# A two-layer decoder kernel: stacked keys of the cross attentions made by the PE, queries and keys swapped, and three steps of the latent attention reordered

## The chip, the cores and the metric

The kernel runs on one core of one Trainium2 chip. The metric is the device time of one execution in microseconds: 1824.03 us before the change, the median of 3 runs (1823.71 to 1827.64). The profiled execution took 1824.85 us; its span, from the first to the last instruction, is 1823.1 us. A profile names the engines PE (matmul; PEld its weight loads), DVE (vector), ACT (scalar), POOL (GpSimd) and SP (which here only issues transfers).

## The reference

Input x is 2 sequences of 1024 tokens with 256 channels; a context has 2 x 154 tokens. Six layers follow each other, each as `x = layernorm(x + layer(x))`:

```
latent attention   kv = (x @ w_kv_down) @ w_kv_up; q = x @ w_q; 16 heads of 64, causal softmax; y @ w_out
cross attention 0  q = x Wq + bq; k, v = ctx Wk + bk, ctx Wv + bv; 16 heads of 16, mask (bool), softmax; @ Wo + bo
FFN with products of tokens as extra weights
gated linear attention
cross attention 1  as 0, but Wq, Wk, Wv are one 16 x 16 matrix per head, no bias on q, k, v; mask (int32)
experts            8 experts, top 2, capacity 640
```

The change touches the latent attention and both cross attentions. Everything is float32; products of queries and keys are made as sums of a high part (rounded to the PE's fast format, fp32r) and a low part, the rest.

## The kernel before

Each layer is a function that writes out the program of each engine by hand, with semaphores between them: no scheduler orders anything. An engine's instructions run in the order in which they are written, and a wait holds all that is behind it on that engine. Between two layers stands `layer_norm`, whose engines start together and end together; within it SP loads the weights of cross attention 0 (`core.start_loads(sp, 1)`), which `CrossWeights` (line 854) declares. All other layers' weights are loaded by `core.start_loads(sp)` within cross attention 0, after the first `shift_rows`.

**Start.** `constants_and_loads` (line 121) issues x_chan, x transposed, in 4 transfers of 512 KB. Then the block of `latent_attention` opens: ACT issues w_down (128 KB), w_k, w_q, w_v (lines 656 to 659), PE makes the latent keys and values with w_down (L503), ACT copies them (L662), and from then on ACT also waits for POOL's setup of 13 steps (line 432 on).

**Latent attention.** 8 pairs of heads, for each 2 sequences (halves): a half has 12 steps s (`HS`). In a step PE makes the scores of step s + 2 for two heads (L588, L589, L591), ACT their exponentials (L692), POOL adds these up by key (L471), and at every odd step PE multiplies two steps' exponentials with the values (L605, 128 x 64 weights, one head in columns 0 to 63, the other in 64 to 127). Between scores and values PE fits side uses: projections for the next half (L512, L515, L519), rough scores whose maxima DVE takes (L531, L534), transposes of maxima to rows (L563), and two sums (L540) of POOL's adds over the partitions: `ones` is [128, 32], so each head's sum fills 32 columns. `side(half, s, last)` (line 244) lists them in the order in which every engine takes them: sum 0 at s = 2, sum 1 at s = 10, ahead of the others of the step. Side uses share a ring of 4 PSUM banks, freed in that order. DVE copies the sums (L796), SP compacts them (L375), DVE inverts (L802), SP spreads the inverse through DRAM (L380, L384), POOL scales y (L476). At the end (tail) PE projects the output in 8 groups of two halves (L641); ACT and DVE split y into high (L727) and low (L825); the last sum is taken by PE after group 0 and copied by DVE (L836) ahead of the low parts of group 1.

**Cross attention.** The scores need stacks. A stacked query (`qs`, L1066) has for each of the two heads of a pair 64 partitions: high, low, high part (16 each), a row of shifts (minus the maximum) and zeros. A stacked key (`ks`, L1052) has high, high, low, and ones (L1057), block-diagonal over the two heads, so one matmul gives both heads' scores with all three products. Both stacks are filled by transfers of 16 partitions, since an engine cannot move data across partitions at will. Prologue, in the order of `PROLOGUE` (line 974), which PE, ACT and DVE all follow over a ring of 3 banks:

1. keys 0, 1 (PE L1148, ACT high L1260 or L1257, DVE low L1308 or L1305), then SP issues 28 transfers of stacks and ones, after DVE's memset of `ks` (L1348);
2. queries 0 of the first 512 tokens; PE, ACT and DVE wait here for all 28 transfers. DVE before that makes the masks (L1353) and after it copies the keys beyond 128 (L1360);
3. values of the context (L1153, L1156), DVE copies L1318, L1316;
4. queries 1 of the next 512 tokens, each half once the stack 0 of that half is loaded;
5. 32 maxima of rough scores (PE L1161, L1163, DVE L1322), their transposes to rows (L1168, L1327), and `shift_rows`, two transfers (L1077), for which the first scores wait (L1194, L1196).

SP issues 12 transfers for queries 0 and 12 for queries 1 (6 a half), POOL clears `qs` in one memset (L1103), fills constants (9 steps of `setup`) and adds the output bias to x (L1127). Then the main part runs: 4 groups of 512 queries with 20 steps each.

Of the kernel before, what the change touches and what calls it, by code (L numbers as in the profile page):

```python
# [13 lines left out]
P = 128  # L14
# [52 lines left out]
class Core:  # L67


    def __init__(self, nc, stack):  # L70
# [25 lines left out]
        self.x_loaded = self.sem("x_and_context_loaded")  # L96
        self.weights = {}
# [22 lines left out]
def constants_and_loads(core, d):  # L120

    nc = core.nc
    with ExitStack() as st:
# [4 lines left out]
        def _(sp):  # L128
            for g, loaded in enumerate(core.xT_loaded):
                cols = slice(g * BANK, (g + 1) * BANK)  # L130
                sp.dma_start(core.xT[:, :, cols], d["x_chan"].rearrange("(k p) n -> p k n", p=P)[:, :, cols]).then_inc(loaded, 16)
# [88 lines left out]
def latent_attention(core, d):  # L220
# [58 lines left out]
    with ExitStack() as st:  # L279
# [6 lines left out]
        w_down = sb("w_down", [P, KT, RANK])  # L286
# [13 lines left out]
        ones = sb("ones", [P, SUMS])  # L300
# [3 lines left out]
        sums = sb("sums", [2 * SUMS, S])  # L304
# [15 lines left out]
        wd_loaded, lat_done, lat_copied = sem("wd_loaded"), sem("lat_done"), sem("lat_copied")  # L320
# [26 lines left out]
        def _(sp):  # L347
# [23 lines left out]
            def compact_sums(n, done):  # L371

                sp.wait_ge(n_free, n + 1)
                for h in range(2):
                    sp.dma_start(compact[h * SUMS:(h + 1) * SUMS, :], sums[h * SUMS:h * SUMS + 1, :]).then_inc(sums_loaded, 16)  # L375
# [55 lines left out]
        def _(pool):  # L431
# [13 lines left out]
            def add(i, half, s, first, last):  # L445
# [7 lines left out]
                if j == 1 and not (first and half == 0):  # L453
                    if g == 1:
                        h0, i0 = (half - 1, i) if half > 0 else (B - 1, i - 1)
                        at = AT_LAST if last and half > 0 else AT
                        pool.wait_ge(n_free, NPRO + NB * i0 + at[h0, 10, ("sum", 1)] + 1)
                    else:
                        at = AT_LAST if last else AT
                        pool.wait_ge(n_free, NPRO + NB * i + at[half, 2, ("sum", 0)] + 1)  # L460
# [37 lines left out]
        def _(pe):  # L498
            pe.wait_ge(wd_loaded, 16)
# [119 lines left out]
            def pair(i, first, last):  # L619
# [26 lines left out]
            for g in range(TG):  # L646
# [3 lines left out]
                if g == 0:  # L650
                    wait(pe, n_free, END - NR + 1)
                    sum_of(0, side_bank(NPRO + len(AT_LAST)), ADDS * B * PAIRS).then_inc(n_done, 1)

        @block.scalar
        def _(act):
            act.dma_start(w_down[:, :, :], d["L0_attn_w_kv_down"].rearrange("(k p) n -> p k n", p=P)).then_inc(wd_loaded, 16)
# [85 lines left out]
        def _(dve):  # L742
# [31 lines left out]
            def side_use(i, half, use, at, n, made, first):  # L774
# [15 lines left out]
                elif first and half == 0 and use[1] == 0:  # L790
                    nc.vector.tensor_copy(sums[:, 0:P], bank[0:2 * SUMS, 0:P]).then_inc(n_free, 1)
# [1485 lines left out]
```

## Time and profile before

| part | us |
|---|---|
| latent attention, start to its last matmul | 0 to 663 |
| cross attention 0, start to first scores | 676.6 to 744.9 |
| cross attention 1, start to first scores | 1300.5 to 1365.7 |
| span | 1823.1 |
| the profiled execution | 1824.85 |
| median of 3 runs | 1824.03 |

A group of rows below says which view it is from. In rows of a timeline the columns are: start, duration (of the first start to the last end where xN are merged), engine, line, operation, outputs <- inputs, shape, count, and in brackets the idle time of that engine before, with what ended it. Matmul durations include the time in which results drain, so the distance between two starts, not the duration, is what a pass takes. A float32 matmul shows as two passes.

### The profile page before, as it was taken

What the parts mean: (1) busy time and instruction counts of PE and PEld (TensorE: products, weight loads), DVE (VectorE), ACT (ScalarE), POOL (GpSimd) and SP (SyncE); (2) the same over time, 40 slices, a digit from 0 to 9 for tenths busy, and PEclk for the clock granted to TensorE, in tenths of its full rate; (3) what the DMA queues carried; (4) which work ended last, traced back from release to release, by engine and by line L of the source; (5) the groups of instructions that cost most, each with busy time, mean ns of one, the idle gap of its engine ahead of it and who ended that gap; (6) DMA issues with size and microseconds to landing.
All of it is one profiled execution on the core that took longest, in us unless ns stands there. A gap on an engine that the chain in (4) does not pass through costs nothing. (4 is left out here: it accounts for less than half of the span.)

```text
span 1823.1 us, 21071 instructions
## 1 busy us (share of the span) xinstructions
PE 1481.9 (81%) x6785; PEld 871.3 (48%) x6785; DVE 906.1 (50%) x1730; ACT 538.2 (30%) x983; POOL 594.5 (33%) x568
## 2 busy tenths in 40 slices
PE   6999999999999874899799887768359994099950
PEld 3555555555555662444456632224334544077740
DVE  4655565555554562555451369992645544021125
ACT  2444444454444320234332140004104341012200
POOL 3556665665566423000020105552500000600025
PEclk9999999999999896999899998788779997599985
DMA  3232122122212314521000000000252201224313
GB/s 85 64 87 50 44 55 51 42 47 53 51 37 71 116 45 74 134 37 19 1 1 0 1 0 0 0 1 0 91 75 37 37 1 53 102 94 145 109 58 109
DMA packets 77541, 94.69 MB, mean 52 GB/s; under 512 B 15570, under 2 KB 55075, under 8 KB 77219
## 3 DMA queue, kind: packets, MB, share of 16 engines
q1 hardware_dynamic: 73698, 85.05, 19.2%
q0 software_dynamic: 3072, 8.39, 1.5%
q8 instruction: 38, 0.62, 0.1%
q10 hardware_dynamic: 704, 0.39, 0.1%
q14 instruction: 29, 0.23, 0.1%
HBM read 44.95 MB, written 16.91 MB: 34 GB/s over the span
## 5 line engine op out<-in xcount | busy, mean ns | idle before, releaser
L692 ACT ACTIVATE x_tok<-mla_banks 128x512 f32<-128x512 f32 (+3 forms) x384 | 177.8, 490 | 303.8 <-PE mla_banks L591 161.5
L471 POOL TENSOR_TENSOR mla_sums_by_key<-mla_sums_by_key,x_tok 128x512 f32<-128x512 f32 (+3 forms) x256 | 227.7, 917 | 86.9 <-ACT x_tok L692 85.5
L180 POOL TENSOR_TENSOR ln_rstd<-ln_var_eps,minus_half 128x16 f32<-128x16 f32 x6 | 17.5, 2919 | 555.5 <-DVE ln_var_eps L171 555.5
L765 DVE TENSOR_REDUCE mla_part_max<-mla_banks 128x1 f32<-128x512 f32 (+3 forms) x256 | 133.8, 578 | 62.4 <-PE mla_banks L534 32.3
L588 PE MATMUL mla_banks<-mla_q_split,mla_k_high 128*128 128x512 f32 (+3 forms) x384 | 159.0, 415 | 0.0
L605 PE MATMUL mla_banks<-x_tok,mla_v_tok 128*64 128x512 f32 (+3 forms) x768 | 145.0, 498 | 0.6 <-ACT mla_y_chan L699 0.6
L589 PE MATMUL mla_banks<-mla_q_and_shift,mla_k_low_and_one 128*128 128x512 f32 (+3 forms) x384 | 133.2, 347 | 0.0
L1267 ACT ACTIVATE x_scratch<-x_banks 128x512 f32<-128x512 f32 x160 | 90.7, 600 | 143.4 <-PE x_banks L1196 108.5
L531 PE MATMUL mla_banks<-mla_k_high,mla_q_split 128*128 128x512 f32 (+3 forms) x384 | 127.3, 411 | 1.4 <-DVE mla_q_split L751 0.5
L1322 DVE TENSOR_REDUCE x_neg_max<-x_banks 128x2 f32<-128x308 f32 x256 | 105.8, 473 | 43.1 <-PE x_banks L1163 43.1
L1654 PE MATMUL gla_acc<-gla_q_state,gla_collect 128*128 128x512 f32 x128 | 84.2, 792 | 47.9 <-POOL gla_q_state L1730 47.9
L1730 POOL TENSOR_TENSOR gla_q_state<-gla_state,gla_q_chan 128x1024 f32<-128x1024 f32 x32 | 77.1, 2410 | 110.6 <-DVE gla_state L1851 110.6
L1851 DVE TENSOR_TENSOR_SCAN gla_state<-gla_decay,gla_kv 128x1024 f32<-128x1024 f32 x32 | 104.5, 3269 | 0.0
L588 PEld LDWEIGHTS mla_banks<-mla_q_split,mla_k_high 128*128 128x128 f32 x384 | 74.2, 193 | 59.7 <-issue 52.6
L1163 PE MATMUL x_banks<-x_k_stack,x_q_stack 128*128 128x308 f32 x256 | 92.9, 412 | 0.0
L471 POOL TENSOR_TENSOR mla_sums_by_key<-x_tok 128x512 f32<-128x512 f32 (+1 forms) x64 | 71.5, 1138 | 60.9 <-ACT x_tok L692 60.9
L2084 POOL DMA_INDIRECT moe_gathered<-results_by_expert,moe_from_row x32 | 30.4, 949 | 182.9 <-DMA results_by_expert<-moe_y_expert 173.4
L2050 ACT ACTIVATE moe_hidden<-moe_up,moe_b 128x384 f32<-128x384 f32 (+1 forms) x64 | 33.7, 527 | 178.1 <-PE moe_up L2017 178.1
L531 PEld LDWEIGHTS mla_banks<-mla_k_high,mla_q_split 128*128 128x128 f32 x384 | 71.6, 198 | 29.8 <-issue 25.0
L1148 PE MATMUL x_banks<-x_chan,x_wq 128*128 128x512 f32 x48 | 32.7, 810 | 61.5 <-DMA x_k_stack<-x_ones 48.2
L1161 PE MATMUL x_banks<-x_mask_tok,ident_bf 128*128 128x308 bf16 x256 | 77.1, 308 | 6.2 <-DVE x_chan_low L1308 2.5
L2167 DVE TENSOR_TENSOR moe_y_expert<-moe_dn,moe_b 128x256 f32<-128x256 f32 x40 | 17.0, 425 | 129.6 <-PE moe_dn L2029 129.6
(260 smaller groups left out, 2902.8 us busy)
## 6 DMA issues: line engine op xcount, KB each, us to landing
mla_k_high<-mla_k_high SPq DMA_DIRECT2D x64, 128.0 KB, 2.3
mla_q_and_shift<-mla_q_split SPq DMA_DIRECT2D x64, 128.0 KB, 2.3
mla_inv_sum<-mla_inverse_sums SPq DMA_DIRECT2D x32, 256.0 KB, 3.9
x_q_stack<-x_chan_high SPq DMA_DIRECT2D x64, 128.0 KB
moe_w<-in_moe_w SPq DMA_DIRECT2D x16, 512.0 KB, 5.7
rows_by_expert<-zeros SPq DMA_DIRECT2D x10, 512.0 KB, 4.2
moe_x_expert<-rows_by_expert SPq DMA_DIRECT2D x8, 640.0 KB, 5.0
results_by_expert<-moe_y_expert SPq DMA_DIRECT2D x8, 640.0 KB, 4.1
```

Of the source, the lines that this page charges most:

```text
L471: nc.gpsimd.tensor_tensor(so_far, before, pT[:, slot + h, 0:n], ALU.add).then_inc(add_done, 1)
L531: done = nc.tensor.matmul(bank[:, 0:n], q_split[:, h, b * S + t * P:b * S + (t + 1) * P], k_high[:, h, b * S + first:b * S + first + n], s ...
L588: nc.tensor.matmul(bank, k_high[:, h, keys], q_split[:, h, queries], start=True, stop=False)
L589: done = nc.tensor.matmul(bank, k_low[:, h, keys], q_shift[:, h, queries], start=False, stop=(j < QT * g))
L605: done = nc.tensor.matmul(outp[HEAD[h], BANK - n:], v[:, half * SEQ_TILES + j, h, :], pT[:, slot + h, 0:n], start=(j == 0), stop=(j == QT ...
L692: nc.scalar.activation(pT[:, c % PR, 0:n], ring_t[:, c % TR, 0:n], ACT.Exp).then_inc(exp_done, 1)
L765: nc.vector.tensor_reduce(dst, side_bank(at)[:, 0:size], AX, ALU.max, negate=True).then_inc(n_free, 1)
L1163: done = nc.tensor.matmul(bank[:, 0:2 * CTX], qs[:, g % 2, p, t * P:(t + 1) * P], ks[:, g // PER_SEQ, p, :], start=False, stop=True)
L1267: nc.scalar.activation(pT[:, c % PR, :], ring_t[:, c % TR, :], ACT.Exp, scale=SCALE).then_inc(exp_done, 1)
L1322: done = nc.vector.tensor_reduce(neg_max[:, t, :, p], bank[:, 0:2 * CTX].rearrange("p (h n) -> p h n", h=2), AX, ALU.max, negate=True)
L1654: done = nc.tensor.matmul(acc[:, GB * b + c, :], collect[:, e, :], qs[:, u % 2, c * BANK:(c + 1) * BANK], start=(e == 0), stop=(e == WIDE ...
L1851: nc.vector.tensor_tensor_scan(state[:, u % 2, :], decay[:, b * S:(b + 1) * S], kv[:, u % 2, :], 0.0, ALU.mult, ALU.add).then_inc(scan_don ...
```

## The change

1. `w_down` becomes a tile of `Core`, and SP loads it ahead of x_chan.
2. Sums: `ones` is [128, 64], each head fills 64 columns, DVE copies 128 partitions. Sum 0 moves from s = 2 to s = 1, sum 1 from s = 10 to s = 9, each the last of its step, and PE takes it after the values of the step. In the tail PE takes the last sum between the two halves of the first projection, DVE copies it between the two low parts of group 1.
3. Cross attentions: weights for keys come stacked from the host ([128, k, 8 pairs, 128], 1 MB for cross attention 0, placed where the FFN's w1 comes later; 512 KB for cross attention 1), so PE makes per pair a matmul whose 128 rows already are the stack. ACT writes high into all rows, DVE then writes the low rows over the high ones, a bias of 1 makes the row of ones. The 28 transfers, `ones` and their semaphore go. POOL clears the off-diagonal halves of `ks` and clears `qs` in three pieces.
4. Prologue: queries 0, keys 0 to 7, 16 maxima, queries 1, 16 maxima, rows, values. The masks' transfers have two semaphores; DVE makes the token mask before the keys, the two others after 9 maxima, the copies of the rest before the values. Loads of weights are issued in another order, with the queries' first.

```diff
         def _(sp):
+            sp.dma_start(core.w_down[:, :, :], d["L0_attn_w_kv_down"]...).then_inc(core.w_down_loaded, 16)
             for g, loaded in enumerate(core.xT_loaded):
...
-        own = {1: [("row", 0)], 2: [("sum", 0)], 10: [("sum", 1)]}
+        own = {1: [("row", 0)]}
+        closing = {1: [("sum", 0)], 9: [("sum", 1)]}
...
-        return own.get(s, []) + ([] if last and half == B - 1 else others.get(s, []))
+        return own.get(s, []) + ([] if last and half == B - 1 else others.get(s, [])) + closing.get(s, [])
...
-                    done = nc.tensor.matmul(bank[h * SUMS:(h + 1) * SUMS, :], ones[:, :], acc[:, g, h, :], start=True, stop=True)
+                    done = nc.tensor.matmul(bank[HEAD[h], :], ones[:, :], acc[:, g, h, :], start=True, stop=True)
...
-                    for use, bank_at, n in numbered(i, at // HS, at % HS, last):
-                        side_use(i, at // HS, use, bank_at, n, first)
+                    uses = numbered(i, at // HS, at % HS, last)
+                    for use, bank_at, n in uses:
+                        if use[0] != "sum":
+                            side_use(i, at // HS, use, bank_at, n, first)
                     if at % 2 == 1:
                         values(i, at - 1)
+                    for use, bank_at, n in uses:
+                        if use[0] == "sum":
+                            side_use(i, at // HS, use, bank_at, n, first)
...
                 for half in range(2):
                     project(g, half)
-                if g == 0:
-                    wait(pe, n_free, END - NR + 1)
-                    sum_of(0, side_bank(NPRO + len(AT_LAST)), ADDS * B * PAIRS).then_inc(n_done, 1)
+                    if g == 0 and half == 0:
+                        wait(pe, n_free, END - NR + 1)
+                        sum_of(0, side_bank(NPRO + len(AT_LAST)), ADDS * B * PAIRS).then_inc(n_done, 1)
...
-    PROLOGUE = ([("keys", 0, m) for m in range(KT)] + [("queries", 0, m) for m in range(KT)]
-                + [("values", b, rest) for b in range(B) for rest in range(2)]
-                + [("queries", 1, m) for m in range(KT)] + natural(0) + [("rows", 0, None)])
+    FIRST = natural(0)
+    PROLOGUE = ([("queries", 0, m) for m in range(KT)] + [("keys", 0, p) for p in range(PAIRS)] + FIRST[:len(FIRST) // 2]
+                + [("queries", 1, m) for m in range(KT)] + FIRST[len(FIRST) // 2:] + [("rows", 0, None)]
+                + [("values", b, rest) for b in range(B) for rest in range(2)])
...
-            sp.wait_ge(setup, 2)
+            sp.wait_ge(cleared, 2)
             for m in range(KT):
                 stack_queries(0, m)
+            sp.wait_ge(setup, 1)
...
-            step.after(nc.gpsimd.memset(qs[:, :, :, :].bitcast(F32), 0.0))
+            for half in range(2):
+                nc.gpsimd.memset(qs[:, 0, half * HALF:(half + 1) * HALF, :].bitcast(F32), 0.0).then_inc(cleared, 1)
+                pool.wait_ge(cleared, half + 1)
+            for par in range(2):
+                nc.gpsimd.memset(ks[(1 - par) * P // 2:(2 - par) * P // 2, :, :, par * CTX:(par + 1) * CTX].bitcast(F32), 0.0
+                                 ).then_inc(cleared, 1)
+                pool.wait_ge(cleared, par + 3)
+            step.after(nc.gpsimd.memset(qs[:, 1, :, :].bitcast(F32), 0.0))
...
+                if what == "keys":
+                    parts = [a // HALF] if block_diagonal else list(range(KT))
+                    for k in parts:
+                        done = nc.tensor.matmul(bank[:, 0:B * CTX], w_k[:, k - parts[0], a, :],
+                                                core.ctxT[:, k, :, :].rearrange("p b n -> p (b n)"),
+                                                start=(k == parts[0]), stop=(k == parts[-1]))
...
                     t, p = a
+                    if (g, t, p) == (0, 0, 0):
+                        pe.wait_ge(cleared, 4)
+                    if g == 0 and t == 0:
+                        pe.wait_ge(n_free, AT["keys", 0, p] + 1)
...
+                if what == "keys":
+                    for par in range(2):
+                        rows_of = slice(par * P // 2, (par + 1) * P // 2)
+                        done = nc.scalar.activation(ks[rows_of, :, a, par * CTX:(par + 1) * CTX],
+                                                    bank_of(use)[rows_of, 0:B * CTX].rearrange("p (b n) -> p b n", b=B),
+                                                    ACT.Identity, bias=bias_k[rows_of, a:a + 1])
...
+                if what == "keys":
                     dve.wait_ge(split_act, SPLITS.index(use) + 1)
+                    for par in range(2):
+                        r = par * P // 2 + 2 * DH
+                        stack = ks[r:r + DH, :, a, par * CTX:(par + 1) * CTX]
+                        done = nc.vector.scalar_tensor_tensor(
+                            stack, bank[r:r + DH, 0:B * CTX].rearrange("p (b n) -> p b n", b=B), bias_k[r:r + DH, a:a + 1],
+                            stack.bitcast(F32), ALU.add, ALU.subtract)
```

## Rows read from the trace of the kernel before

**Rows 1.** Part 1 of the page: busy time of PE.
```profile
PE 1481.9 (81%) x6785; PEld 871.3 (48%) x6785; DVE 906.1 (50%) x1730; ACT 538.2 (30%) x983; POOL 594.5 (33%) x568
```

**Rows 2.** Windows: stretch, length, busy of PE, PEld, DVE, ACT, POOL, clock, DMA.
```profile
200.00:300.00 100.00, 100.00 (x537) 57.34 (x536) 57.59 (x113) 45.64 (x95) 60.56 (x69) 1.00 0.19 44
676.60:702.50 25.90, 2.31 (x8) 1.44 (x8) 10.27 (x6) 1.03 (x2) 25.03 (x17) 0.63 0.28 70
702.50:744.90 42.40, 32.49 (x110) 15.65 (x110) 18.80 (x49) 2.75 (x4) 0.00 (x0) 0.82 0.56 76
```

**Rows 3.** Timeline of the kernel's start, and x_chan's time from issue to landing.
```profile
3.20 0.45 ACTq L656 DMA_DIRECT2D mla_w_down<-in_L_attn_w_kv_down  x1
10.30 2.93 PE L503 MATMUL mla_banks<-x_chan,mla_w_down 128*128 128x512 f32 x3 [10.30 <-DMA mla_w_down<-in_L_attn_w_kv_down]
16.29 0.29 POOL L443 CAST mla_causal<-mla_causal 128x128 bf16<-128x128 f32 x1
21.45 0.58 ACT L676 CAST mla_k_high<-mla_banks 64x512 fp32r<-64x512 f32 x1 [1.29 <-PE mla_banks L515]
...
DMA to landing us min/median/max: 4.1/5.9/7.7
```

**Rows 4.** Timeline of PE and POOL in the latent attention, around three sums.
```profile
232.90 0.23 PE L591 MATMUL mla_banks<-mla_causal,ident_bf 128*128 128x128 bf16 x1
...
234.61 0.34 PE L588 MATMUL mla_banks<-mla_q_split,mla_k_high 128*128 128x384 f32 x1
...
244.24 0.23 PE L591 MATMUL mla_banks<-mla_causal,ident_bf 128*128 128x128 bf16 x1
...
244.83 0.34 PE L588 MATMUL mla_banks<-mla_q_split,mla_k_high 128*128 128x384 f32 x1
...
253.99 2.25 POOL L471 TENSOR_TENSOR mla_sums_by_key<-mla_sums_by_key,x_tok 128x256 f32<-128x256 f32 x4
...
269.09 1.05 PE L540 MATMUL mla_banks<-mla_sums_by_key,mla_ones 128*32 128x512 f32 x4
...
602.51 1.05 PE L540 MATMUL mla_banks<-mla_sums_by_key,mla_ones 128*32 128x512 f32 x4
```

**Rows 5.** Timeline of PE in the latent tail.
```profile
621.07 0.48 PE L641 MATMUL mla_banks<-mla_q_split,mla_k_high 128*128 128x256 f32 x2 [2.01 <-DVE mla_k_low_and_one L825]
```

**Rows 6.** Timeline of PE and SP in the prologue of cross attention 0.
```profile
702.52 6.13 PE L1148 MATMUL x_banks<-x_chan,x_wq 128*128 128x512 f32 x8 [23.56 <-DMA x_k_stack<-x_ones]
707.89 0.63 SPq L1066 DMA_DIRECT2D x_q_stack<-x_chan_high  x1
716.67 2.76 PE L1148 MATMUL x_banks<-x_chan,x_wq 128*128 128x512 f32 x4 [1.48 <-DMA x_q_stack<-x_chan_high]
722.64 2.04 PE L1148 MATMUL x_banks<-x_chan,x_wq 128*128 128x512 f32 x2 [3.20 <-DMA x_q_stack<-x_chan_high]
727.81 12.42 DVE L1322 TENSOR_REDUCE x_neg_max<-x_banks 128x2 f32<-128x308 f32 x32
741.72 1.43 SPq L1077 DMA_DIRECT2D x_q_stack<-x_shift_rows  x2
744.86 0.48 PE L1194 MATMUL x_banks<-x_mask_rest,ident_bf 128*128 128x512 bf16 x1 [3.88 <-DMA x_q_stack<-x_shift_rows]
```

**Rows 7.** By source line: count, duration in ns (min/median/max), first and last start, forms.
```profile
L1103 POOL MEMSET x_q_stack<- x2: 6929/6929/6929, 677.0 to 1300.9; 128x8192 f32 x2
L1353 DVE TENSOR_SCALAR x_mask_tok<-x_scratch x2: 2632/2650/2668, 682.6 to 1312.6; 128x2464 bf16<-128x2464 uint8 x1, 128x2464 bf16<-128x2464 int32 x1
L1353 DVE TENSOR_SCALAR x_mask_key<-x_scratch x2: 1222/1422/1621, 685.2 to 1315.1; 128x2048 bf16<-128x2048 uint8 x1, 128x2048 bf16<-128x2048 int32 x1
L1308 DVE SCALAR_TENSOR_TENSOR x_chan_low<-x_banks,x_bias_col,x_chan_high x10: 417/751/753, 681.8 to 798.4; 128x512 fp32r<-128x512 f32 x8, 128x308 fp32r<-128x308 f32 x2
L1260 ACT ACTIVATE x_chan_high<-x_banks,x_bias_col x10: 517/687/688, 678.0 to 797.7; 128x512 fp32r<-128x512 f32 x8, 128x308 fp32r<-128x308 f32 x2
```

**Rows 8.** Timeline of PE: first scores of cross attention 1.
```profile
1365.69 0.59 PE L1194 MATMUL x_banks<-x_mask_rest,ident_bf 128*128 128x512 bf16 x1 [3.89 <-DMA x_q_stack<-x_shift_rows]
```

More of the change, by code:

```diff
@@ L96, in __init__ @@
         self.x_loaded = self.sem("x_and_context_loaded")
+        self.w_down = sb("mla_w_down", [P, KT, P])
+        self.w_down_loaded = self.sem("mla_w_down_loaded")
         self.weights = {}
@@ L284, in sem @@
             return core.sem("mla_" + n)
-        w_down = sb("w_down", [P, KT, RANK])
+        w_down = core.w_down
         w_q = sb("w_q", [P, KT, P])
@@ L303, in latent_attention @@
         acc = sb("sums_by_key", [P, 2, 2, BANK])
-        sums = sb("sums", [2 * SUMS, S])
+        sums = sb("sums", [P, S])
         compact = sb("sums_compact", [2 * SUMS, S // SUMS])
@@ L840, in _ @@
                         low_of_y(g + 1, half)
+                        if g == 0 and half == 0:
+                            dve.wait_ge(n_done, END + 1)
+                            nc.vector.tensor_copy(sums[:, 0:BANK], side_bank(NPRO + len(AT_LAST))).then_inc(n_free, 1)
                 if g == 0:
@@ L1101, in _ @@
             step = Links(pool, setup)
-            step.after(nc.gpsimd.memset(ones[:, :], 1.0))
-            step.after(nc.gpsimd.memset(qs[:, :, :, :].bitcast(F32), 0.0))
+            for half in range(2):
[6 more added lines that the diff above has]
+            step.after(nc.gpsimd.memset(qs[:, 1, :, :].bitcast(F32), 0.0))
             step.after(nc.gpsimd.memset(ctx_rest[:, :, :, :], 0.0))
@@ L1252, in high_part @@
                 act.wait_ge(n_done, AT[use] + 1)
-                if what == "queries" and g == 0:
-                    act.wait_ge(ks_loaded, KS_LOADS)
-                n = B * CTX if what == "keys" else BANK
-                if block_diagonal:
-                    done = nc.scalar.copy(high[:, a, 0:n], bank_of(use)[:, 0:n])
-                else:
-                    j = 1 if what == "keys" else 0
-                    done = nc.scalar.activation(high[:, a, 0:n], bank_of(use)[:, 0:n], ACT.Identity, bias=bias_col[:, j, a:a + 1])
+                if what == "keys":
[4 more added lines that the diff above has]
+                                                    ACT.Identity, bias=bias_k[rows_of, a:a + 1])
+                elif block_diagonal:
+                    done = nc.scalar.copy(high[:, a, :], bank_of(use))
+                else:
+                    done = nc.scalar.activation(high[:, a, :], bank_of(use), ACT.Identity, bias=bias_q[:, a:a + 1])
                 done.then_inc(split_act, 1)
@@ L1347, in _ @@
             op = ALU.not_equal if mask_value[0] == "hidden" else ALU.is_equal
-            nc.vector.memset(ks[:, :, :, :].bitcast(F32), 0.0).then_inc(cleared, 1)
             for use in PROLOGUE:
-                if use[0] == "queries" and use[1:] == (0, 0):
-                    dve.wait_ge(mask_loaded, 48)
-                    for dst, src in ((mask_tok[:, :, :], raw_tok), (mask_key[:, :], raw_key), (mask_rest[:, :], raw_rest)):
-                        nc.vector.tensor_scalar(dst, src, 0.0, mask_value[1], op, ALU.mult).then_inc(mask_ready, 1)
-                    dve.wait_ge(ks_loaded, KS_LOADS)
+                if use[0] == "keys" and use[2] == 0:
+                    dve.wait_ge(mask_tok_loaded, 16)
+                    nc.vector.tensor_scalar(mask_tok[:, :, :], raw_tok, 0.0, mask_value[1], op, ALU.mult).then_inc(mask_ready, 1)
+                if use[0] == "values" and use[1:] == (0, 0):
                     dve.wait_ge(setup, SETUP)
@@ L1364, in _ @@
                 side_use(use)
+                if use == ("maxima", 0, (0, HALF // 2)):
+                    dve.wait_ge(mask_loaded, 32)
+                    for dst, src in ((mask_key[:, :], raw_key), (mask_rest[:, :], raw_rest)):
+                        nc.vector.tensor_scalar(dst, src, 0.0, mask_value[1], op, ALU.mult).then_inc(mask_ready, 1)
             dve.wait_ge(bias_added, 1)
```

121 lines of the change are left out of this document (62 added, 59 removed).

## The prediction

> **What bounds the kernel now.** The page comes first: PE is busy 81% of the span, DVE, the next, 50% [rows 1]. The windows then tell which limit each stage has: in the latent attention's steady state PE is busy 100 of 100 us at the full clock, while at the start of the first cross attention it is busy 2.31 of 25.90 us, and then 32.49 of 42.40 at 0.82 of the clock [rows 2]. So the latent attention pays for every PE slot, and a cross attention begins with some 68 us in which PE mostly waits. The timeline tells for what. The reader is to see the start of the kernel, where PE waits for w_down [rows 3]; a sum among its neighbours [rows 4]; one wait in the latent tail [rows 5]; and the prologue, where PE waits 23.56 us for the last stack of keys and then for the stacks of queries [rows 6].
>
> **First load.** PE starts at 10.30, released by w_down, which ACT issued at 3.20 behind 2 MB of x_chan; the first transfer of x_chan lands 4.1 us after its issue at 0.8 [rows 3]. Changed, w_down is issued first and x_chan 0.5 later, so PE can start at about 5.5. It keeps 4.3 us at 1.2 GHz (0.85 us a pass, three passes from 10.30), then 0.43 a pass: the 16 passes end near 15, not 19.5. The last of x_chan (7.7 us to landing, from an issue now at 2.8) is there at 10.5. Next comes POOL's setup, for which ACT waits: it ends at 16.58, and the block opens 0.5 later because SP issues one transfer more: 17.1. ACT's first high part moves from 21.45 to 17.1: **4.3 us**. Bounds: 0 (w_down as late as now) and 4.9 (setup not later).
>
> **Sums in the latent attention.** From the L591 before a sum (232.90) to the L588 behind it (234.61), with two L531 of 512 columns, pass 1.71 us; the same without a sum takes 0.59 (244.24 to 244.83). So a sum costs 1.12 [rows 4]. In its new place, right behind the values, whose width of 64 it now has, its two heads run side by side as two pairs of passes of 512 columns: 0.85, with entry and exit already paid by the values. Gain 0.27 at 30 places, 0.1 at the last: **8.2 us**. Bounds: 0, if PE is not what sets the half, and 31 x 0.35 = 10.9. I take 8.2, as PE shows no idle there [rows 2]. Width matters: at 602.51 a sum of 32 columns already follows values and is as long, 1.05, as the one at 269.09 [rows 4]. The Trainium skill (TensorEngine Tiling (Array Packing), Key Properties) has it that a change of tiling mode drains the engine. By that rule place and width are both needed; without it a sum of 32 columns behind the values would gain as much.
> The new wait: PE stands at its sum until POOL's adds are in, and behind it stand the next scores, ACT's exponentials and then POOL itself. POOL ends the adds of a half at 256.24 and the next sum 0 is due at 269.09: 13 us ahead. DVE copies 128 partitions in place of 64, of the same length. SP's compaction keeps its order.
>
> **Tail.** PE stands 2.01 us for DVE's low part before 621.07 [rows 5]: DVE had held it behind the copy of the sum that PE makes only after both halves of the first projection. With the sum between the halves the low part is ready and PE goes on 2.1 us earlier: **2.1 us** (bounds 0 and 2.6). The last inverse comes 3 us earlier, so it is not late behind it.
>
> **First cross attention**, from 676.6 to the scores at 744.86. Removed: 28 transfers that stack keys and ones, PE's and DVE's wait for them, DVE's memset of the stack. The new order, step by step:
> - Queries 0: 2 x 4 passes of 0.43 (PE comes warm from the layer norm), 676.65 to 680.1. ACT 0.69 and DVE 0.75 each: free at 680.1 and 681.9 [rows 7]. POOL clears the first half stack in two steps of 1.8 (a quarter of 6.93 each, plus the wait): 680.4. SP's mask transfers are out by then. First stack issued at 680.4.
> - A stack of six transfers takes 8.8 us from first issue (707.89) to landing (716.67), the next six 6.0 more (722.64), though SP issues one per 0.63 [rows 6]: the transfers set the rate, 1.0 us for 128 KB. Landings 689.2 and 695.2.
> - Keys, 8 in place of 2. PE: 4 passes of 308 columns, 1.03. ACT: two copies of 64 x 308, between 0.40 and 0.58 each (L676's 64 x 512 took 0.58 [rows 3], 128 x 308 took 0.52 [rows 7]); I take 0.52. DVE: two of 16 x 308, 0.42 to 0.5 each [rows 7], 0.94 in all. DVE makes the token mask first, 2.67, to 684.6. With three banks the chain then runs at 1.04 a key and ends at 692.7. Bounds 692 and 700 (ACT and DVE strictly in turn).
> - POOL clears the key stack, 2 x 2.1 (its rate by [rows 7]), 684.6, perhaps 3 us later beside DVE's mask; not the last.
> - 16 maxima at 0.39 of DVE (32 took 12.42) are 6.2; in their midst the two other masks, 1.62 and, of the same shape, at most as much, I take 1.3 [rows 7]: 701.8. Queries 1: 8 passes, 3.4, and the split of the last: 704.4. 16 maxima: 710.7. Rows, 1.5 as before (740.23 to 741.72): 712.2.
> - The row transfers took 3.14 from issue to release (741.72 to 744.86 [rows 6]): 715.3. But 12 transfers of queries 1, issued from 702.8, stand before them: 702.8 + 8.8 + 6.0 = 717.6 less the two steps they share; I take 717.2. Values (16 passes of 256 columns, 3.4 to 6.8 us at the two levels) and DVE's copies of the rest fit in.
> Scores at 717.2: **27.5 us**. The loads of weights grow by 0.9 MB and have the layer norm's 11 us; POOL's setup grows by 4 and ends near 698. Both cost nothing while PE starts at 676.6 and values come last; late weights would cost 1 to 3 us.
>
> **Second cross attention**, from 1300.5 to 1365.69 [rows 8]. Half the passes in keys and queries, but a mask of 3.3 MB, whose last part was in only at 1312.6 [rows 7]. Its token part (1.26 MB) is issued first and, by size, lands near 1306.5: DVE's mask to 1309.7, keys to 1317. The stacks of queries, issued from 1304.3, come behind the 2 MB of the two other masks: 1312 + 6.2 = 1318.3, and 1324.3. Then 16 maxima and two masks 1327, queries 1 1329.4, 16 maxima 1335.7, rows 1337.2; the twelve transfers of queries 1, from 1328, end at 1342, the row with them: 1342.5, that is 23.2. I take **22**, for some ten maxima at 1.2 GHz after PE's rest. The Trainium skill (DMA: Bandwidth & Descriptors, Queues, rings and completion order) says that a DMA engine takes the descriptors of a ring in order. By it the stacks come behind the masks and the rows behind the stacks, as I count; rival 3 is what would happen without it.
>
> **Sum.** 4.3 + 8.2 + 2.1 + 27.5 + 22 = 64.1. The profiled execution took 1824.85 us (span 1823.1), the median is 1824.03, 0.8 less. 1824.85 - 64.1 = 1760.75: I forecast 1761.
>
> **Rivals.**
> 1. The sums give nothing: ACT and POOL close the loop of a half, and PE's full 100 us are only its pipeline. Against it: POOL is busy 60.56 and ACT 45.64 of those 100 us [rows 2]. 1761 + 8 = 1769.
> 2. The clock: keys, maxima, queries run at 1.2 GHz because PE pauses between them. 32 maxima x 0.13 and 8 passes x 0.42 are 7.5 in the first, 5.9 in the second: 1774. For it: 0.82 of the clock in that stretch now [rows 2]. Against: the work stands closer together.
> 3. Transfers don't queue: rows land before the stacks (2 us in each attention), and the second one's stacks beside the masks (3): 1754.
> 4. The keys come last: ACT and DVE in turn, 7 us in the first; in the second the token mask is in only with the others (1312.6), 5 us: 1773.
> 5. Slower than before: PE stands at the moved sums. Adds that come later than the 13 us of lead hold PE, PE holds the scores, these hold ACT and POOL, so the lag is paid anew in each half and not caught up. With 15 halves it eats the gain from 64/15 = 4.3 us of wait a half. At 6 us: 1761 + 90 = 1851. POOL's present lead speaks against it.
> 6. It doesn't do what it says: the stacks of queries need the time that the stacks of keys leave, since six transfers then share the queue with masks and weights; prologues shrink by 15 us each: 1761 + 19.5 = 1780.
>
> **Chances.** Forecast 0.52 (1755 to 1766), rivals 1 to 6 0.10, 0.12, 0.10, 0.10, 0.02, 0.04. 0.2%, some 3.6 us, is about what a measurement of this kernel tells from no change: faster 0.96, same 0.02, slower 0.02. Range 1750 to 1779.
>
> **What would show it.** Halves of the latent attention half a microsecond shorter, sums at 0.85. L676 at 17. No wait before L641. First stack landing 12.6 us after the start of the first cross attention, keys ending 3.5 later; from its start to the scores 41 us in place of 68, in the second 43 in place of 65; row transfers landing with the last stack. Wrong: keys later than 5 us behind the first stack, PE waits at L540, a gain under 50 us.

## The result: 1779.5 us, faster, but 18.5 us short of the forecast

The changed kernel takes 1779.51 us (median of four runs, 1778.49 to 1782.53) beside 1823.87 for the kernel before: ratio 0.9757, 95% interval 0.9738 to 0.9776. The forecast was 1761, with a range of 1750 to 1779; the time lies half a microsecond above its upper end.

The profiled execution has a span of 1780.8 us, 42.3 less than before; it is the slowest of the four (1782.53), so the stages below show some 2 us less gain than the medians' 44.4. Layer norms cut the kernel into stages: POOL's reciprocal root (L180 before, L183 after) runs six times, and the difference of its starts says where the time went (GLA is the gated linear attention, MoE the layer of experts).

```
stage, us                          before   after   gained  forecast
latent attention (to 1st root)      666.6   648.1    18.5     14.6
cross attention 0: prologue          68.2    53.0    15.2     27.5
  its scores to the next root       155.3   153.1     2.2      0
FFN, GLA                            389.8   390.2    -0.4      0
cross attention 1: prologue          65.1    50.7    14.4     22
  its scores to the next root       149.6   153.1    -3.5      0
MoE                                 295.5   299.4    -3.9      0
```

Of the page, the line that answers to [rows 1]; PE is as busy as before, in less time:

```profile
PE 1482.6 (83%) x6821; PEld 882.6 (50%) x6821; DVE 928.4 (52%) x1756; ACT 552.5 (31%) x1011; POOL 599.8 (34%) x574
```

Windows of the changed kernel, columns as in [rows 2]: the latent attention's steady state, the two halves of each prologue (split where PE goes on after its long wait), then the three stretches from the first scores of a cross attention to the next root, and MoE.

```profile
200.00:300.00 100.00, 100.00 (x536) 57.78 (x536) 59.82 (x112) 49.02 (x98) 60.35 (x66) 1.00 0.22 51
658.30:689.00 30.70, 18.30 (x64) 10.48 (x64) 25.96 (x32) 9.58 (x18) 27.33 (x20) 0.84 0.52 79
689.00:711.30 22.30, 19.63 (x77) 10.79 (x78) 13.61 (x37) 1.38 (x2) 0.00 (x0) 0.92 0.68 102
1265.10:1296.00 30.90, 15.78 (x44) 8.08 (x44) 23.23 (x32) 9.32 (x18) 27.40 (x20) 0.74 0.65 160
1296.00:1316.00 20.00, 15.26 (x64) 9.26 (x65) 13.40 (x37) 1.17 (x2) 0.00 (x0) 0.89 0.59 81
...
711.30:864.40 153.10, 138.91 (x716) 70.64 (x716) 75.82 (x200) 55.71 (x100) 0.04 (x1) 0.99 0.23 49
1316.00:1469.10 153.10, 140.50 (x708) 71.85 (x708) 75.55 (x200) 55.36 (x100) 0.02 (x1) 0.94 0.13 23
1469.10:1768.50 299.40, 176.09 (x756) 137.88 (x756) 71.68 (x201) 39.92 (x74) 65.66 (x73) 0.77 0.30 95
```

Before, PE worked 34.80 of the 68.3 us of the first prologue [rows 2], now 37.93 of 53.0. The reader is to see DVE in the first half: it shows 25.96 busy of 30.70 us, and one of its instructions is not what it was. Timeline of the changed kernel, first cross attention, then the second:

```profile
677.57 8.82 POOL L1135 TENSOR_TENSOR x_tok<-x_tok,x_bias_out 128x4096 f32<-128x4096 f32 x1
679.16 8.31 DVE L1391 TENSOR_SCALAR x_mask_key<-x_scratch 128x2048 bf16<-128x2048 uint8 x1
687.39 1.22 DVE L1391 TENSOR_SCALAR x_mask_rest<-x_scratch 128x2048 bf16<-128x2048 uint8 x1
689.05 0.44 PE L1177 MATMUL x_banks<-x_mask_tok,ident_bf 128*128 128x308 bf16 x1 [9.32 <-DVE x_neg_max L1347]
...
1272.16 2.45 DVE L1376 TENSOR_SCALAR x_mask_tok<-x_scratch 128x2464 bf16<-128x2464 int32 x1 [3.59 <-DMA x_scratch<-in_x_mask]
1275.79 2.00 PE L1149 MATMUL x_banks<-ctx_chan,x_wk_stack 128*128 128x308 f32 x3 [6.38 <-DVE x_k_stack L1325]
1284.52 8.86 POOL L1135 TENSOR_TENSOR x_tok<-x_tok,x_bias_out 128x4096 f32<-128x4096 f32 x1
1289.55 4.92 DVE L1391 TENSOR_SCALAR x_mask_key<-x_scratch 128x2048 bf16<-128x2048 int32 x1
1294.38 1.21 DVE L1391 TENSOR_SCALAR x_mask_rest<-x_scratch 128x2048 bf16<-128x2048 int32 x1
1296.04 0.44 PE L1177 MATMUL x_banks<-x_mask_tok,ident_bf 128*128 128x308 bf16 x1 [5.65 <-DVE x_neg_max L1347]
```

DVE's mask for the keys took 1.62 and 1.22 us before [rows 7]; here 8.31 and 4.92. POOL adds the output bias to x (128x4096) at the same time. That addition ends at 686.39 and 1293.38, and the mask ends 1.08 and 1.09 us later, about what a mask of this size takes alone. A DVE instruction that needs one microsecond and ends one microsecond after POOL's, wherever it began, has not run slowly: it has stood. Meanwhile PE stands 9.32 and 5.65 us for the maxima behind it.

The ends of the prologues, which answer to [rows 6] and [rows 8]: rows leave at 704.68 and land at 711.29.

```profile
703.34 0.60 PE L1184 MATMUL x_banks<-ident,x_neg_max 128*16 128x128 f32 x4 [0.80 <-DVE x_neg_max L1347]
704.68 1.85 SPq L1078 DMA_DIRECT2D x_q_stack<-x_shift_rows  x2
711.29 0.38 PE L1210 MATMUL x_banks<-x_mask_rest,ident_bf 128*128 128x512 bf16 x1 [0.82 <-DMA x_q_stack<-x_shift_rows]
...
1316.00 0.38 PE L1210 MATMUL x_banks<-x_mask_rest,ident_bf 128*128 128x512 bf16 x1 [3.21 <-DMA x_q_stack<-x_shift_rows]
```

### The profile page after: what moved, and what is told of

Same layout as the page of the kernel before. It is cut to its first block and busy times, and to the rows that moved or that the text cites. A ratio compares the mean times of both kernels' runs of the same rounds, so it can differ in the third digit from the quotient of the medians.

```text
span 1780.8 us, 21155 instructions
## 1 busy us (share of the span) xinstructions
PE 1482.6 (83%) x6821; PEld 882.6 (50%) x6821; DVE 928.4 (52%) x1756; ACT 552.5 (31%) x1011; POOL 599.8 (34%) x574
## 5 line engine op out<-in xcount | busy, mean ns | idle before, releaser
L183 POOL TENSOR_TENSOR ln_rstd<-ln_var_eps,minus_half 128x16 f32<-128x16 f32 x6 | 17.5, 2921 | 520.5 <-DVE ln_var_eps L174 520.5
L480 POOL TENSOR_TENSOR mla_y_chan<-mla_y_chan,mla_inv_sum 128x512 f32 (+1 forms) x32 | 42.8, 1339 | 109.1 <-DMA mla_inv_sum<-mla_inverse_sums 101.9
L609 PEld LDWEIGHTS mla_banks<-x_tok,mla_v_tok 128*64 128x64 f32 x768 | 46.9, 136 | 64.4 <-issue 48.8
```

Source lines behind the costliest of these rows:

```text
L609: done = nc.tensor.matmul(outp[HEAD[h], BANK - n:], v[:, half * SEQ_TILES + j, h, :], pT[:, slot + h, 0:n], start=(j == 0), stop=(j == QT ...
```

## The experiments

The theory: the prologues fell short because POOL's long addition holds something that DVE's mask needs; the rest is the place of the masks, the queue of transfers in front of the rows, and the granted clock. The main rival: the mask was slow for a reason of its own, and the shortfall is the clock. Rival 6 of the prediction has the very number, 1780, and prologues that shrink by 15 us, by stacks of queries that come late. Ten kernels ran; e2 to e5, which take the edits apart, stand in the text and not in the table. "The late addition" is e1, on which e6, e7, e9 and e10 build.

```
kernel                          us (median)  ratio to before      prologue 0, 1 (us)
before                            1824        1                     68.2   65.1
changed                           1779.5      0.9738 to 0.9776      53.0   50.7
e1 addition late                  1764.7      0.9659 to 0.9706      46.0   44.7
e8 addition in 16 pieces          1766.1      0.9665 to 0.9701      46.3   46.5
e6 e1, rows ahead of a stack      1764.9      0.9651 to 0.9697      43.1   44.3
e7 e1, masks in DVE's gap         1763.0      0.9636 to 0.9682      41.9   43.5
e10 e7 with e6's edit             1754.8      0.9600 to 0.9627      41.6   39.9
e9 e10, masks last in the 2nd     1756.3      0.9608 to 0.9641      40.7   36.9
```

**e1, the addition waits for the masks**

```diff
             pool.wait_ge(w_loaded, LOADS)
+            pool.wait_ge(mask_ready, 3)
             nc.gpsimd.tensor_tensor(core.x[:, :, :], core.x[:, :, :], ...
```

> The changed kernel with one edit: in both cross attentions POOL waits for all three masks (mask_ready 3) before its long addition of the output bias (8.8 us). Theory (the addition locks DVE out of an SBUF path): DVE's mask_key falls from 8.31 to about 1.6 us in the first attention and from 4.92 to about 1.2 us in the second, ending about 6.7 and 3.7 us earlier; PE's idle time before the next maxima shrinks with it, and with PE cold for less long some 1 to 2 us more come back: 9 to 13 us less than the changed kernel, 1767 to 1771. Rival (the mask is slow for its own reasons, late DMA or PSUM): the two masks stay at 8.31 and 4.92, time the same within 2 us.

Measured 1764.7, 14.8 less than the changed kernel, just over the 9 to 13 expected. Timeline of DVE, POOL and PE in it, first attention:

```profile
679.01 1.23 DVE L1392 TENSOR_SCALAR x_mask_key<-x_scratch 128x2048 bf16<-128x2048 uint8 x1
680.15 1.22 DVE L1392 TENSOR_SCALAR x_mask_rest<-x_scratch 128x2048 bf16<-128x2048 uint8 x1
681.56 8.87 POOL L1136 TENSOR_TENSOR x_tok<-x_tok,x_bias_out 128x4096 f32<-128x4096 f32 x1 [4.33 <-DVE x_mask_rest L1392]
681.82 0.30 PE L1178 MATMUL x_banks<-x_mask_tok,ident_bf 128*128 128x308 bf16 x1 [2.34 <-DVE x_neg_max L1348]
```

Both masks are back at 1.23 and 1.22, in the second attention too, and PE stands 2.34 us in place of 9.32. The main rival is out. So is rival 6: in the changed kernel's prologues PE's only waits for `x_q_stack` are those for the rows, 0.82 and 3.21 us. The prologues shrink by 7.0 and 6.0 us. The profile's span is 20.4 shorter, since the stretch behind the second one's scores ran at 0.98 of the clock in place of 0.94 (149.4 us in place of 153.1) and MoE took 295.9 in place of 299.4; the medians differ by 14.8, which is 1.8 more than the two prologues give.

**e8, the same addition in sixteen pieces, at its old place**

```diff
-            nc.gpsimd.tensor_tensor(core.x[:, :, :], core.x[:, :, :], ...
+            for t in range(TILES):
+                done = nc.gpsimd.tensor_tensor(core.x[:, t, :], core.x[:, t, :], bias_out[:, :], ALU.add)
```

> The changed kernel with POOL's addition of the output bias in 16 pieces of 128x256 at its old place. Theory (one POOL instruction holds the path for its whole length, and DVE gets in between two): DVE's mask_key waits for one piece, 0.6 us, so it takes 1.8 to 2.5 us in place of 8.31 and 4.92; POOL's pieces wait in turn: 8 to 12 less than the changed kernel, 1768 to 1772. Rival (the path is slow for DVE as long as POOL adds, whatever the length of an instruction): masks at 5 to 8 us, 1779.5.

Measured 1766.1, just under the 1768 to 1772 expected. Timeline, first attention:

```profile
677.25 12.96 POOL L1136 TENSOR_TENSOR x_tok<-x_tok,x_bias_out 128x256 f32<-128x256 f32 x16
678.91 1.52 DVE L1391 TENSOR_SCALAR x_mask_key<-x_scratch 128x2048 bf16<-128x2048 uint8 x1
680.36 1.74 DVE L1391 TENSOR_SCALAR x_mask_rest<-x_scratch 128x2048 bf16<-128x2048 uint8 x1
```

A piece takes 0.72 us, and the two that met a mask 1.70 each; the masks take 1.52 and 1.74 in place of 1.23. Both engines stand in turn, each for what is left of one instruction of the other. So the hold lasts for an instruction, not for the work. The Trainium skill (SBUF — State Buffer, Who interferes with whom) states such a rule: DVE in a two-port mode and POOL take a shared pair of ports for a whole instruction, and whoever is second is blocked. The traces agree on the hold and its length, with 8.31 for 1.23 us; that it is these ports, no run here can show.

**e2 and e3, the latent edits alone, the cross attentions' alone**

> The kernel before with the latent attention's edits alone (first load, wide sums at the new places, tail). From the stage times of the two traces: 18.5 us less than before, 1805.5. If the sums' place and width gave only what the prediction said, 14.6 less, 1809.4. Rival (part of the latent gain needs the other stages' edits, or the clock of later stages shifts with it): anything outside 1801 to 1811.

> The kernel before with the cross attentions' edits alone. From the stage times: 17.3 in the first and 10.8 in the second, 28 us less than before, but of the rest (+4.3 in the other stages) some is the clock's phase: 1796 to 1801. If the prologues gain what the two traces show (15.3 and 14.3) and the clock of the later stages is chance, 1794. By the prediction it would be 49.5 less, 1774.

Measured 1808.1 and 1798.1, that is 16.5 and 26.5 less than the 1824.6 of the kernel before. Their sum is 43.0, and both edits together gave 44.4 (1823.87 less 1779.51): the parts add up within what a run tells apart. e3's masks took 8.22 and 6.23 us, so the hold comes with the cross attentions' edits alone. e2 came out 2.6 us above the 1805.5 expected, e3 within its 1796 to 1801.

**e4 and e5, width and place of the sums**

e4 has `ones` of 32 columns again at the new places, e5 keeps 64 columns and puts the sums back:

```diff
-        own = {1: [("row", 0)]}
-        closing = {1: [("sum", 0)], 9: [("sum", 1)]}
+        own = {1: [("row", 0)], 2: [("sum", 0)], 10: [("sum", 1)]}
```

> The changed kernel with sums of 32 columns in place of 64, at the new places. If the width matters (a change of tile width drains TensorE): each of the 30 sums costs 0.25 to 0.35 us more, a half of the latent attention is back near 36.0 us (35.35 now), the whole 8 to 10 us slower, 1788 to 1790. Rival (place alone gives the gain, as the values already stand before the sum): the half stays at 35.35 and the time at 1779.5, within 2 us.

> The changed kernel with sums of 64 columns (as changed) but at the old places, ahead of the scores, apart from the values. With sums of 32 at the new places the time was 1784.7, 5.2 over the changed kernel. If place and width are each worth something by themselves, this one gives the other part: half of the 10 us back, 1784 to 1786. If every change of tile width or every break in the stream costs the same and only both edits together save, as the drain rule has it, 1788 to 1790. Rival (place is worth nothing): 1779.5.

Measured 1784.7 and 1797.0 (e5 from 1788.2 to 1800.0). Both missed what was expected of them: e4 lies between its two values, and e5 above all three of its own. The period of a half (two sums) is steady to 0.02 us and says more than the total: by it, over 15 halves, e4 loses 3.5 us and e5 11.1 against the changed kernel, where the medians have 5.2 and 17.5. In the profiles the latent attention itself is 3.4 and 14.2 us longer (651.5 and 662.3 in place of 648.1); what e5 loses beyond its period stays open. The period is read from the starts of PE's sums, one half apart. The kernel before, whose next such start is the 269.09 of [rows 4], and the changed one:

```profile
233.06 1.05 PE L540 MATMUL mla_banks<-mla_sums_by_key,mla_ones 128*32 128x512 f32 x4
```

```profile
244.98 1.03 PE L544 MATMUL mla_banks<-mla_sums_by_key,mla_ones 128*64 128x512 f32 x4
280.34 1.03 PE L544 MATMUL mla_banks<-mla_sums_by_key,mla_ones 128*64 128x512 f32 x4
```

The same difference in all four kernels:

```
period of a half, us        32 columns    64 columns
old place                     36.03         36.10
new place                     35.59         35.36
```

Place alone is worth 0.44, width alone costs 0.07, and both together save 0.67. The prediction took from the Trainium skill (TensorEngine Tiling (Array Packing), Key Properties: a change of mode drains the engine) that place and width are both needed. The runs agree in part: width pays only behind values of the same width, but place pays without it. The values in front of the sums show why. First the changed kernel, then e4:

```profile
243.43 1.72 PE L609 MATMUL mla_banks<-x_tok,mla_v_tok 128*64 128x512 f32 x8
...
245.94 0.50 PE L592 MATMUL mla_banks<-mla_q_split,mla_k_high 128*128 128x512 f32 x1
```

```profile
244.57 1.72 PE L609 MATMUL mla_banks<-x_tok,mla_v_tok 128*64 128x512 f32 x8
246.22 1.05 PE L544 MATMUL mla_banks<-mla_sums_by_key,mla_ones 128*32 128x512 f32 x4
247.20 0.50 PE L592 MATMUL mla_banks<-mla_q_split,mla_k_high 128*128 128x512 f32 x1
```

From the first value to the next scores: 2.51 us with a wide sum, 2.63 with a narrow one; the same without a sum (229.86 to 231.73 before) 1.87. A sum therefore costs 0.64 or 0.76 behind values, and 1.12 by itself: some 0.96 us pass from the start of a sum to the next full product (244.98 to 245.94), and behind the values much of this is paid anyway. The narrow one pays 0.12 for its other width. By these rows two wide sums a half would save 0.96, and the period shows 0.67; where the difference goes stays open. A sum's duration says nothing of this: behind the values the narrow one lasts 1.05 us, as it does ahead of the scores.

**e6, the rows ahead of the last stack** (on e1)

```diff
-            for m in range(KT):
-                stack_queries(1, m)
-            shift_rows(0)
+            stack_queries(1, 0)
+            shift_rows(0)
+            stack_queries(1, 1)
```

> The changed kernel with POOL's late addition (1764.7) and one more edit: SP issues the shift rows ahead of the last six transfers of queries 1. Theory (transfers finish in the order of issue): the rows land up to 3.5 us earlier in the second attention, where PE waits 3.87 for them (1302.76), and 0.8 in the first, where values end just before: 2.5 to 4.5 less, 1760 to 1762. Rival (the row transfers take 6.5 us by themselves, not in a queue): 1764.7, within 1.5.

Measured 1764.9: no gain, a miss. Yet the transfers did as the theory says. In e1 the rows of the second attention are issued at 1296.19 and awaited until 1302.76, here from 1301.20 to 1304.34: 6.57 and 3.14 us. The first prologue became 2.9 us shorter (43.1), but FFN and GLA, where no instruction differs, took 393.4 us in place of 390.3. In the second attention what it won was spent earlier in the same prologue: the clock was 0.81 where e1 had 0.89. Its windows, first e1, then e6:

```profile
1258.00:1302.70 44.70, 28.70 (x108) 15.39 (x108) 32.31 (x68) 10.48 (x20) 27.43 (x20) 0.89 0.71 147
```

```profile
1260.10:1304.40 44.30, 30.77 (x109) 16.91 (x110) 32.66 (x68) 10.48 (x20) 27.37 (x20) 0.81 0.58 133
```

**e7, the two large masks into DVE's gap** (on e1)

```diff
-                if use == ("maxima", 0, (0, HALF // 2)):
+                if use == ("maxima", 0, (QT - 1, HALF - 1)):
```

> The changed kernel with POOL's late addition (1764.7) and one more edit: DVE makes the two large masks behind the 16th maximum in place of the 9th, where it waits 2.76 us for the next queries anyway. PE stands 2.58 us before 681.82 and 1283.66 now; both go: 2.4 us less in each attention, and a PE that does not pause keeps its clock: 4 to 7 less, 1758 to 1761. Rival (DVE is the bound of the prologue and its gap only moves): 1764.7.

Measured 1763.0: not to be told from e1, where 4 to 7 less were expected. The prologues shrank by 4.1 and 1.2 us, where 2.4 each were foreseen. The stretches behind them took it back; windows of this kernel from the scores to the next root, where e1 had 153.1 at 0.99 and 149.4 at 0.98:

```profile
699.90:855.50 155.60, 140.91 (x704) 72.01 (x716) 75.94 (x200) 55.72 (x100) 0.00 (x0) 0.96 0.23 49
...
1299.30:1453.20 153.90, 140.52 (x696) 72.15 (x708) 75.62 (x200) 55.36 (x100) 0.00 (x0) 0.93 0.13 22
```

No instruction differs there. Over all kernels from the changed one on, the stretch of the second attention ran between 148.2 and 153.9 us, as its clock went (1.00 and 0.93), and MoE, which no edit touches, between 295.2 and 299.4.

**e10 and e9** (on e7)

e10 adds e6's edit. e9 has three more edits in the second attention: SP loads the two large masks behind the stacks of queries 0, POOL's addition waits for no mask, and DVE makes the token mask behind the keys and the large ones behind the rows. The last of these:

```diff
-                if use[0] == "keys" and use[2] == 0:
+                if use == (("maxima", 0, (0, 0)) if block_diagonal else ("keys", 0, 0)):
                     dve.wait_ge(mask_tok_loaded, 16)
...
-                if use == ("maxima", 0, (QT - 1, HALF - 1)):
+                if use == (("rows", 0, None) if block_diagonal else ("maxima", 0, (QT - 1, HALF - 1))):
```

> The kernel with POOL's late addition, large masks in DVE's gap, and shift rows ahead of the last six stack transfers. In the second attention the rows landed 6.57 us after their issue behind stacks and 3.1 ahead of them, though the earlier run without the gap did not show it in its time. Theory: prologue of the second attention 40 us in place of 43.5, the first 41.9 as before (values end it): 1759 to 1761. Rival (what the prologue gives is lost again where the clock falls at the end of the stage): 1763.

> The kernel with POOL's late addition, large masks in DVE's gap and shift rows ahead of the last stack, and for the second attention alone: the token mask behind the keys, the two large masks (2 MB) loaded behind the stacks of queries 0 and made behind the rows, POOL's addition at once. Now the keys there end at start+19 because DVE waits for the token mask (start+7), and the first stack lands at start+18 behind the large masks. Theory: the stack lands at start+12 to 13, the keys end at start+12, maxima begin at start+15 in place of 18, the rows at start+33, scores 38 to 40 us after the start (43.5 with the gap alone, 44.7 with the late addition alone). The whole 3 to 6 less than the gap kernel (1763): 1757 to 1760. Rival (the 2 MB of masks come too late and hold DVE behind the rows): 43 or more, 1762.

Measured 1754.8 and 1756.3 (five runs each), not to be told apart, both 68 to 70 us less than before and 23 to 25 less than the changed kernel. e10 takes the second prologue from 43.5 to 39.9, so the place of the row transfers is worth its 3.4 us there. In the whole e10 gained 8.2 us on e7, more than its two prologues gave (0.3 and 3.6); the rest is in the stretches that no edit touches and is not shown to be its own. PE still stands 6.38 us in the midst of the keys there, and 1.69 for a stack; e9 takes the first away. The first maxima, e10 (start 1256.2), then e9 (start 1256.1):

```profile
1266.70 4.56 PE L1150 MATMUL x_banks<-ctx_chan,x_wk_stack 128*128 128x308 f32 x8 [6.38 <-DVE x_k_stack L1326]
1273.95 0.35 PE L1178 MATMUL x_banks<-x_mask_tok,ident_bf 128*128 128x308 bf16 x1 [1.69 <-DMA x_q_stack<-x_chan_high]
```

```profile
1268.65 1.46 DVE L1384 TENSOR_SCALAR x_mask_tok<-x_scratch 128x2464 bf16<-128x2464 int32 x1
1270.17 0.44 PE L1185 MATMUL x_banks<-x_mask_tok,ident_bf 128*128 128x308 bf16 x1 [4.08 <-DVE x_mask_tok L1384]
```

Maxima begin 14.1 us after the start in place of 17.8, and the prologue is 36.9, below the 38 to 40 expected. In the total it doesn't show; MoE took 299.4 in e9's profile and 297.7 in e10's.

## Why the prediction was wrong

**The step that failed** is "in their midst the two other masks, 1.62 and, of the same shape, at most as much, I take 1.3". It priced the masks as if nothing held them, without asking what POOL does at that time. In the first attention the masks had been made before POOL's addition (ended 687.98, addition from 693.42), and the change moved them into it. They cost 9.4 and 6.0 us, not 2.9 and 2.4; e1 gives back 14.8 us and lands at 1764.7, within 4 of the forecast. That nearness is in part chance: the latent attention gave 3.9 more than forecast, while e1's prologues are still 5 and 1.5 us longer than the forecast had them.

Two signs were at hand. The prediction has POOL's setup end near 698, with the long addition behind it, and by its own steps the two masks stand there too, from 9 maxima after 692.7 (696.2) to 699. And the trace before shows in small how the two engines hold each other. Timeline of the kernel before, first attention, then the second:

```profile
683.99 1.70 POOL L1104 MEMSET x_ctx_rest<- 128x512 f32 x1
685.76 2.78 POOL L1107 COPY x_ctx_rest<-ctx_chan 128x104 f32<-128x104 f32 x4
...
1307.91 0.52 POOL L1104 MEMSET x_ctx_rest<- 128x512 f32 x1
1308.50 0.92 POOL L1107 COPY x_ctx_rest<-ctx_chan 128x104 f32<-128x104 f32 x4
...
1316.51 9.65 POOL L1127 TENSOR_TENSOR x_tok<-x_tok,x_bias_out 128x4096 f32<-128x4096 f32 x1
```

In the first attention, where DVE makes masks from 682.56 to 687.98, POOL's memset and copies take 1.70 and 2.78 us; in the second, with no mask beside them, 0.52 and 0.92. There the addition met the end of the last mask and took 9.65 us in place of 8.80. The 1.62 us of the first attention's mask [rows 7], 1.23 in e1, fit this too; the prediction took them as the bare cost.

None of the six rivals named this. The nearest in mechanism, the clock (1774), was right in sign and part of the rest. Rival 6 had the number (1780, prologues 15 us shorter each; measured 1779.5, 15.2 and 14.4), but not the cause, so its number came true by luck.

The gains in the profiles beside those forecast: latent attention 3.9 us more, the two prologues 12.3 and 7.6 less, the stretches that no step touches 5.6 less, layer norms 0.2 less, in all 42.3 in place of 64.1.

**Cross attention 0**, forecast 41 us from start to scores, measured 53.0 (the prediction's own times give 744.86 - 717.2 = 27.7, it took 27.5). The chain up to the keys held: first stack issued at start+3.7 as said, keys ended at start+16.6 (forecast 16.1, from rows of other shapes). Then the hold, 6.7 us more on DVE. PE, having stood 9.32 us, came back at the low level: the second half of the prologue has 0.92 of the clock, so 3.6 of its 22.3 us were at 1.2 GHz, worth at most 1.8. The masks' place ahead of DVE's gap is the second miss: e7, which mends it, takes the prologue from 46.0 to 41.9; PE's wait was 2.34 of that. The third is small: values ended PE's work at 710.5, just ahead of the rows.

**Cross attention 1**, forecast 43, measured 50.7. The hold is 3.7 us on DVE; e1, which takes it off, makes the prologue 6.0 shorter. The token mask was awaited until start+6.9, not 6, and took the keys with it to start+18.7 (forecast 16.5). The rows behind the stacks cost 3.4 us; this was in the sum, and is why e10 goes below the forecast, to 39.9.

**Sums**: forecast 0.27 a place, measured 0.34 (0.67 a half over 15 halves: 10.1 us, forecast 8.2). The size was too small and the sign "sums at 0.85" did not come: a sum lasts 1.03 us, and 0.96 pass to the next full product. Place alone saves 0.44 of the 0.67, so the prediction was too strict in asking for both.

**First load**: PE starts at 5.76 and ACT's first high part at 17.16 (L684), forecast 5.5 and 17.1: 4.3 us, as said. Timeline:

```profile
5.76 9.22 PE L507 MATMUL mla_banks<-x_chan,mla_w_down 128*128 128x512 f32 x16 [5.76 <-DMA x_chan<-in_x_chan]
```

**Tail**: the first projection starts at 594.44 in place of 609.59, and the root 18.5 earlier: the tail gave 3.4, forecast 2.1. The wait of [rows 5] is gone; where the other 1.3 us come from stays open, as do 0.7 us of the 15.15 before the tail (4.3 and 10.1 are accounted for).

**The rest**: the stretches that no step touches lost 5.6 us in all (second scores 3.5, MoE 3.9, FFN and GLA 0.4, while the first scores won 2.2). The same instructions run there, and the length goes with the granted clock: the second scores had 0.99 before and 0.94 after. Whether an edit moves that clock is not settled. The two profiles with the old prologues (before, e2) have 149.6 and 149.7 us for the second scores and 295.5 for MoE; the four with the new prologues and the hold (changed, e3, e4, e5) have 152.1 to 153.1 and 295.7 to 299.4; the six without the hold 148.2 to 153.9 and 295.2 to 299.4. So the new prologues may well have cost part of it, through the clock, and it can't be called chance. The sum had no term for it; a range should hold some 5 us for it in this kernel. What decides where the clock falls at the end of a stage stays open.

Rival 1 (the sums give nothing) is out, by the period of a half, 35.36 in place of 36.03. Rival 5 (PE stands at the moved sums) never came up: PE is busy 100 of 100 us. Rival 3 (transfers don't queue) is refuted by e6: 6.57 us behind the stacks, 3.14 ahead of them. Of rival 4 (keys last) 0.5 us came true in the first attention and 2.2 in the second.

## What to carry to other kernels

When a change moves an elementwise instruction of DVE to another time, look at what POOL runs then: a long POOL instruction over SBUF makes a short copy-like one of DVE wait to its end, and PE with it. Put the long one behind the short ones by a wait, or cut it in pieces; both gave 13 to 15 us here. Before a gain is summed up over a prologue, draw each engine's own line through it: after the change DVE shows 25.96 us of 30.70 in the first half, 7 of them standing, and taking the hold off shortened the prologue by 7.0.

Small transfers that close a chain belong ahead of bulk transfers on the same queue, even if those were ready first: 3.14 us from issue to release in place of 6.57 here.

## What the runs showed of the hardware

- POOL's 128x4096 addition (8.8 us) held DVE's mask instruction (one input, SBUF to SBUF) for up to 7.1 us; DVE's reductions from PSUM (0.39 us) and its subtractions with one input in PSUM (0.75 us) ran at their usual length beside the same addition in e1 (subtractions at 687.25, the addition from 681.56 to 690.43; 16 reductions in 6.25 us from 1288.45 on, the addition from 1283.40 to 1292.29).
- It goes both ways, and for short ones too: POOL's two memsets of the key stack took 5.54 us in the first attention, where the token mask ran beside them, and 4.36 in the second; in e9 the same mask held POOL's four small copies (2.12 us in place of 0.92).
- Cut in 16 pieces the addition took 12.96 us in place of 8.82, of which two pieces stood about one us each.
- Behind products of 64 columns a sum of 32 columns costs 0.12 us more than one of 64; from the start of a sum there to the next full product pass 0.96 us (64) and 0.98 (32).
- The clock of a prologue did not foretell that of the 155 us behind it. First attention, prologue and then the stretch behind: 0.75 and 0.96 before, 0.87 and 0.99 changed, 0.93 and 0.99 in e1, 1.00 and 0.96 in e7.
